# A decoder on one core: where an expert layer's tokens come from, and who makes the marks of the search

**Trace summary.** How to read it: one execution, slowest core, us unless ns; L and a number is a source line. 1 busy time by engine, 2 the same in 40 slices (tenths; PEclk the granted TensorE clock), 3 DMA queues, 4 the chain that set the end, 5 groups by cost and what they waited for, 6 DMA issues and landing times.

```text
span 3580.0 us, 51276 instructions
## 1 busy us (share of the span) xinstructions
PE 2778.1 (78%) x17846; PEld 1920.8 (54%) x17846; DVE 2414.7 (67%) x4090; ACT 1790.6 (50%) x4144; POOL 1433.4 (40%) x943
## 2 busy tenths in 40 slices
PE   4778888888888888877668944788888888738990
PEld 2344455544445555444358933566666666527980
DVE  3999899989989999998476554445455455523336
ACT  3566666656666666665325452244453444423435
POOL 2565555556555555554005552112122121241006
PEclk8789898989889998888669965899999999869995
DMA  2033231233333213332223344333443443334224
GB/s 75 30 65 65 63 67 48 52 62 65 71 62 71 57 43 67 68 56 53 38 79 121 120 144 139 78 85 95 93 101 88 100 98 82 88 107 140 76 70 139
DMA packets 303889, 288.41 MB, mean 81 GB/s; under 512 B 78388, under 2 KB 275140, under 8 KB 300564
## 3 DMA queue, kind: packets, MB, share of 16 engines
q1 hardware_dynamic: 290678, 249.72, 29.0%
q0 software_dynamic: 12960, 35.41, 3.4%
HBM read 197.73 MB, written 87.29 MB: 80 GB/s over the span
## 4 chain that ended last, share of the span: by engine, by line
PE 48%; DVE 28%; issue 6%; ACT 5%; DMA 4%; POOL 3%; SPq 1%; DVEq 0%; POOLq 0%; ACTq 0%
DVE hs L487 9%; PE bank L337 6%; PE bank L183 3%; PE bank L175 3%; DVE nmaxC L508 3%; DVE hs L498 2%; DVE topX L1826 2%; PE bank L1745 2%; PE bank L2201 2%; PE bank L2203 2%; PE bank L2202 2%; PE bank L1639 1%; DVE probsC L513 1%; PE bank L1620 1%; PE bank L377 1%
## 5 line engine op out<-in xcount | busy, mean ns | idle before, releaser
L712 POOL TENSOR_TENSOR hs<-u,b_all 128x1024 f32<-128x1024 f32 x256 | 606.6, 2370 | 547.3 <-DVE hs L487 343.8
L487 DVE TENSOR_TENSOR_SCAN hs<-dA,hs 128x1024 f32<-128x1024 f32 x256 | 678.6, 2651 | 65.1 <-ACT dA L586 43.8
L337 PE MATMUL bank<-hs,ident 128*128 128x512 f32 x1024 | 574.2, 690 | 2.0 <-DVE hs L498 2.0
L586 ACT ACTIVATE dA<-delta,w_A_log 128x255 f32<-128x255 f32 x1024 | 433.7, 505 | 82.3 <-DVE hs L487 81.9
L595 ACT ACTIVATE bank<-bank,nmaxC 128x256 f32<-128x256 f32 x512 | 228.0, 445 | 336.9 <-DVE nmaxC L508 336.6
L498 DVE TENSOR_TENSOR hs<-hs,bank 128x1024 f32<-128x1024 f32 x256 | 312.5, 1221 | 25.4 <-DVE hs L487 0.5
L337 PEld LDWEIGHTS bank<-hs,ident 128*128 128x128 f32 x1024 | 202.8, 220 | 168.8 <-issue 155.1
L330 PE MATMUL bank<-bc,consts 96*128 96x256 bf16 x256 | 77.1, 302 | 165.5 <-DVE hs L498 165.1
L508 DVE TENSOR_REDUCE nmaxC<-bank 128x2 f32<-128x512 f32 x256 | 165.4, 685 | 55.2 <-PE bank L290 55.1
L513 DVE TENSOR_TENSOR probsC<-bank,keepT 128x512 f32<-128x512 f32 x256 | 164.3, 683 | 32.6 <-PE bank L298 32.3
L1826 DVE TENSOR_REDUCE topX<-bank 128x3 f32<-128x384 f32 x256 | 129.9, 551 | 78.6 <-PE bank L1610 78.4
(11 more groups left out here) (457 smaller groups left out, 7736.3 us busy)
## 6 DMA issues: line engine op xcount, KB each, us to landing
b_all<-scratch_b SPq DMA_DIRECT2D x64, 512.0 KB, 3.8
sorted_y<-y_tile SPq DMA_DIRECT2D x141, 128.0 KB, 1.7
scratch_q<-q_parts SPq DMA_DIRECT2D x96, 128.0 KB, 2.0
q_packed<-scratch_q SPq DMA_DIRECT2D x96, 128.0 KB, 4.7
scratch_q<-k_parts SPq DMA_DIRECT2D x96, 128.0 KB, 7.1
k_packed<-scratch_q SPq DMA_DIRECT2D x96, 128.0 KB, 5.1
x_tile<-sorted_x SPq DMA_DIRECT2D x71, 128.0 KB, 2.1
ctxT<-in_ctxT SPq DMA_DIRECT2D x32, 256.0 KB, 6.3
```

The source lines that it names most:

```text
L337: i = nc.tensor.matmul(Y[half].t[:, :], ident[:, :], flat(hs[(g - 1) % 3][:, 2 * half:2 * half + 2, :]), start=state == 0, stop=state == N ...
L487: nc.vector.tensor_tensor_scan(flat(h[:, :, :]), flat(dA[g % 2][:, :, :]), flat(h[:, :, :]), 0.0, ALU.mult, ALU.add).then_inc(S("scanned"), 1)
L586: i = nc.scalar.activation(dA[(g + 1) % 2][:, d, 1:], delta[b % 2][:, d, 1:], ACT.Exp, scale=A[:, d, (g + 1) % NS:(g + 1) % NS + 1])
L712: nc.gpsimd.tensor_tensor(hs[(g + 2) % 3][:, :, :], u[b % 2][:, :, :], b_all[:, (g + 2) % 8, :].unsqueeze(1).broadcast_to([P, DT, T]), ALU ...
```

**Timings so far.**

| what | from the profile, us |
|---|---|
| profiled execution: its own time; its span | 3581.26; 3580.0 |
| second phase, start and routing, 1788 to 1851 | VectorE busy 34.6, TensorE 41.3 of 63 |
| second phase, search, 1851 to 1892 | VectorE busy 41.0, TensorE 20.0 of 41 (granted clock 0.75) |
| second phase, expert loop, 1930 to 2086 | TensorE busy 153.7 of 156 (clock 0.99) |
| third phase, 2190 to 3167 | TensorE busy 797.2, VectorE 467.7 of 977 (clock 0.91) |
| last scatters, blanks, first loads, 3167 to 3200 | TensorE busy 3.3 of 33 |
| VectorE subtraction of 128x512 with GpSimd idle | 0.61 |
| shared expert on ScalarE, one stage: gelu 128x256 twice, three copies 128x512 | 2 x 0.47; 0.63, 0.62, 0.59 |
| GpSimd subtractions of one expert in the fourth phase, 128x1024 | 2.40 + 2.37 |
| gather of the results at the end, 3485 to 3580 | TensorE idle |

**Computes.**

```python
# layer 0: 7 routed experts with biases, and a shared one for every token
sh = gelu(xf @ sw1 + sb1) @ sw2 + sb2
topv, topi = top_k(xf @ gate_w.T + expert_bias, 2); w = softmax(topv)
routed = sum over the two chosen e of  w_e * (gelu(xf @ rw1[e] + rb1[e]) @ rw2[e] + rb2[e])
x = layernorm(x + sh + routed)
...
# layer 1: 8 experts, no biases, hidden width 512
topw, topi = top_k(softmax(xt @ Wg), 2); topw = topw / sum(topw)
out = sum over the two chosen e of  topw_e * (relu(xt @ W1[e]) @ W2[e])
x = layernorm(x + out)
```

**Modification.** In the second phase's search, VectorE makes the marks of eight groups in two operations, and ScalarE multiplies the tile marks by the lane and by the batch tile in five. The logits are computed with the gate as the stationary side, copied out by ScalarE and turned by TensorE one step later; the loads at the start stand in another order, half of the biases are rounded by ScalarE, and the subtractions of the seven routed experts' weights move from GpSimd to VectorE. The third phase ranks and scatters nothing. The fourth phase does the same search as the second, ahead of its loop, and gathers its tiles from the unsorted rows; six experts' weights are made ready before the first gather in GpSimd's order.

```diff
--- before.py
+++ after.py
...
             def vector_marks(self, q):
 
-
-                v, N = nc.vector, self.N
+                at, N = slice(8 * q, 8 * q + 8), self.N
+                dve.wait_ge(self.s("weighed_"), 5 * (q - 1))
                 dve.wait_ge(self.s("found_"), q - 1)
-                for j in range(8):
-                    at = slice(8 * q + j, 8 * q + j + 1)
-                    v.tensor_scalar(self.is_lane[q % 2][:, j, :], self.count_b[:, :], self.lane_f[:, at], None, ALU.is_equal)
-                    v.tensor_scalar(self.of[q % 2][:, j, 0, :], self.count_b[:, 0:N], self.tile_f[:, at], self.lane[:, 0:1], ALU.is_equal, ALU.mult)
-                    i = v.tensor_scalar(self.of[q % 2][:, j, 1, :], self.count_b[:, 0:N], self.tile_f[:, at], self.tile_no[:, at], ALU.is_equal, ALU.mult)
-                i.then_inc(self.s("marked_"), 1)
+                nc.vector.tensor_tensor(self.is_tile[q % 2], self.counting[:, 0:N].unsqueeze(1).broadcast_to([P, 8, N]),
+                                        self.tile_f[:, at].unsqueeze(2).broadcast_to([P, 8, N]), ALU.is_equal).then_inc(self.s("marked_"), 1)
+                nc.vector.tensor_tensor(self.is_lane[q % 2], self.counting[:, :].unsqueeze(1).broadcast_to([P, 8, P]),
+                                        self.lane_f[:, at].unsqueeze(2).broadcast_to([P, 8, P]), ALU.is_equal).then_inc(self.s("marked_"), 1)
+
+            def scalar_marks(self, q):
+
+                act.wait_ge(self.s("place_dma_"), 32)
+                act.wait_ge(self.s("marked_"), 2 * q + 1)
+                act.wait_ge(self.s("found_"), q - 1)
+                of, is_tile = self.of[q % 2], self.is_tile[q % 2]
+                nc.scalar.activation(of[:, :, 0, :], is_tile, ACT.Copy, scale=self.lane[:, 0:1]).then_inc(self.s("weighed_"), 1)
+                for j in range(4):
+                    nc.scalar.activation(of[:, 2 * j:2 * j + 2, 1, :], is_tile[:, 2 * j:2 * j + 2, :], ACT.Copy,
+                                         scale=float(4 * q + j)).then_inc(self.s("weighed_"), 1)
 
             def tensor_find(self, k, q):
 
                 if q == 0:
                     pe.wait_ge(*k.free)
                     k.free = self.s("index_"), 1
-                pe.wait_ge(self.s("marked_"), q + 1)
+                pe.wait_ge(self.s("marked_"), 2 * q + 2)
+                pe.wait_ge(self.s("weighed_"), 5 * q + 5)
...
-                for b in range(BATCH):
-                    yield "l", b
-                    if b % 4 == 3:
-                        yield "c", b // 4
-                        if b < BATCH - 1:
-                            yield "s", b // 4
+                for b in range(BATCH + 1):
+                    if real(b):
+                        yield "l", b
+                    if b % 2 == 0 and b > 0:
+                        yield "t", b // 2 - 1
+                    if b % 4 == 0 and b > 0:
+                        yield "c", b // 4 - 1
+                        if real(b):
+                            yield "s", b // 4 - 1
...
                     if what == "l":
-                        k = LOGITS[i // 4 % 2]
+                        k, at = LOGITS[i // 2 % 2], i % 2 * T
                         pe.wait_ge(S("gate_dma"), 48)
                         pe.wait_ge(S(f"x2_load{i}"), 16)
-                        if i % 4 == 0:
+                        if i % 2 == 0:
                             pe.wait_ge(*k.free)
-                        for tt in range(TT):
-                            for c in range(FT):
-                                at = 8 * (2 * (i % 4) + tt)
-                                m = nc.tensor.matmul(k.t[:, at:at + E0], tokens[:, i, c, tt * P:(tt + 1) * P], gate0[:, c, :],
-                                                     start=c == 0, stop=c == FT - 1)
+                            k.free = S("logits_out"), i // 2 + 1
+                        for c in range(FT):
+                            m = nc.tensor.matmul(k.t[0:E0, at:at + T], gate0[:, c, :], tokens[:, i, c, :], start=c == 0, stop=c == FT - 1)
                         m.then_inc(S("logits_m"), 1)
-                        k.free = S("route_m"), 3 * (i // 4) + 1
+                    if what == "t":
+                        k = CHOICES[i // 2 % 2]
+                        pe.wait_ge(S("logits_out"), i + 1)
+                        if i % 2 == 0:
+                            pe.wait_ge(*k.free)
+                            k.free = S("route_m"), 3 * (i // 2) + 1
+                        for j in range(4):
+                            at = 8 * (4 * (i % 2) + j)
+                            m = nc.tensor.transpose(k.t[:, at:at + E0], logits_T[i % 2][:, j * P:(j + 1) * P], ident[0:E0, 0:E0])
+                        m.then_inc(S("logits_turned"), 1)
...
+                        if i != E0:
+                            low(w2_lo[:, i, :, :], w2_raw[:, w_at[i] % 4, :, :], w2_hi[:, i, :, :], "w2_low0", ("w2_high0", w_at[i] + 1))
+                            low(w1_lo[:, i, :, :], w1_raw[:, w_at[i] % 4, :, :], w1_hi[:, i, :, :], "w1_low0", ("w1_high0", w_at[i] + 1))
...
+                    if what == "marks":
+                        places.scalar_marks(i)
+                    if what == "l" and i % 2:
+                        act.wait_ge(S("logits_m"), i + 1)
+                        act.wait_ge(S("logits_turned"), i // 2 - 1)
+                        nc.scalar.activation(logits_T[i // 2 % 2], LOGITS[i // 2 % 2].t[0:E0, :], ACT.Copy).then_inc(S("logits_out"), 1)
...
                 nc.gpsimd.memset(biases_raw, 0.0).then_inc(S("bias_blank"), 1)
-                for what, i in start():
-                    if what == "w":
-                        n = w_at[i] + 1
-                        pool.wait_ge(S("w1_high0"), n)
-                        nc.gpsimd.tensor_tensor(w1_lo[:, i, :, :], w1_raw[:, w_at[i] % 4, :, :], w1_hi[:, i, :, :].bitcast(FP32), ALU.subtract).then_inc(S("w1_low0"), 1)
-                        pool.wait_ge(S("w2_high0"), n)
-                        nc.gpsimd.tensor_tensor(w2_lo[:, i, :, :], w2_raw[:, w_at[i] % 4, :, :], w2_hi[:, i, :, :].bitcast(FP32), ALU.subtract).then_inc(S("w2_low0"), 1)
+                pool.wait_ge(S("w1_high0"), 1)
+                nc.gpsimd.tensor_tensor(w1_lo[:, E0, :, :], w1_raw[:, 0, :, :], w1_hi[:, E0, :, :].bitcast(FP32), ALU.subtract).then_inc(S("w1_low0"), 1)
+                pool.wait_ge(S("w2_high0"), 1)
+                nc.gpsimd.tensor_tensor(w2_lo[:, E0, :, :], w2_raw[:, 0, :, :], w2_hi[:, E0, :, :].bitcast(FP32), ALU.subtract).then_inc(S("w2_low0"), 1)
 
                 rows_from = scratch_x2.rearrange("b t d -> (b t) d")
                 pool.wait_ge(places.s("index_"), 2)
...
-                load_expert(E0)
+                def load_x2T(b):
+                    nc.sync.dma_start(tokens[:, b, :, :], rows_of(scratch_x2T[b])).then_inc(S(f"x2_load{b}"), 16)
+
                 for dst, src in (gate_load, gbias_load, b1_load):
                     nc.sync.dma_start(dst, src).then_inc(S("gate_dma"), 16)
+                load_x2T(0)
+                load_expert(E0)
+                load_x2T(1)
                 sp.wait_ge(S("bias_blank"), 1)
                 for row in (0, 32):
                     nc.sync.dma_start(biases_raw[row:row + 1], a["biases0"]).then_inc(S("bias_dma"), 16)
-                for b in range(BATCH):
-                    nc.sync.dma_start(tokens[:, b, :, :], rows_of(scratch_x2T[b])).then_inc(S(f"x2_load{b}"), 16)
+                for b in range(2, BATCH):
+                    load_x2T(b)
...
-                    if m == 6 and real(z):
-                        pe.wait_ge(S("zeroed"), 8)
-                        pe.wait_ge(S("route"), 14 * z + 9)
-                        pe.wait_ge(*G[1].free)
-                        k = G[1].t
-                        nc.tensor.matmul(k[:, 0:E1], earlier, both[:, 0, :], start=True, stop=True)
-                        nc.tensor.matmul(k[:, E1:2 * E1], earlier, both[:, 1, :], start=True, stop=False)
-                        nc.tensor.matmul(k[:, E1:2 * E1], ones_r[:, :], both[:, 0, :], start=False, stop=True)
-                        nc.tensor.matmul(k[:, 2 * E1:3 * E1], ones_r[:, :], both[:, 0, :], start=True, stop=False)
-                        nc.tensor.matmul(k[:, 2 * E1:3 * E1], ones_r[:, :], both[:, 1, :], start=False, stop=True).then_inc(S("ranked"), 1)
-                        G[1].free = S("route"), 14 * z + 11
...
-                    dve.wait_ge(sem, 14 * z + 7)
-                    nc.vector.tensor_tensor(picks[:, :, :, :].rearrange("p t k e -> p (t k) e"),
-                                            iota[:, 0:E1].unsqueeze(1).broadcast_to([P, TT * 2, E1]),
-                                            chosen[:, at, :].rearrange("p t k -> p (t k)").unsqueeze(2).broadcast_to([P, TT * 2, E1]),
-                                            ALU.is_equal).then_inc(sem, 1)
-                    dve.wait_ge(sem, 14 * z + 8)
-                    dve.wait_ge(S("ranked"), z)
```

(174 more changed lines are left out.)

91 lines of the change are left out of this document (28 added, 63 removed).

**Predicted.** Each place was bound differently: the search by VectorE, then mostly ScalarE; third phase and expert loop by TensorE. Minus 14, minus 9, zero, minus 6 and minus 7 sum to minus 36: 3543 us, range 3520 to 3566.

**After the run.** The kernel now needs 0.69% less time.

The kernel after took 3561.5 us (median of 10 executions, 3545.03 to 3570.37), the kernel before 3588.43 us beside it (3572.59 to 3595.8). The ratio is 0.9931 with a 95% interval of 0.9911 to 0.9951, or 25 us of 3588 less. The two profiled executions differ by more, 3580.0 and 3543.5 us of span, and 15 us of that stand in the first phase, whose program is the same in both: its last store lands at 1790.5 us before and at 1775.5 us after. So the traces are compared stretch by stretch.

The account below looks back on a forecast made before the run.

Parts of the forecast that it names:

- The search from 41 to 27 us: Second phase, search: few large marking operations replace VectorE's 192 small ones, ScalarE then carries most, some 26 us; minus 14 us.
- The way from the search to the first tile: Second phase, behind the search: GpSimd's last subtraction no longer precedes the gather, most of 10.6 us goes; minus 9 us.
- The routing ahead of the search: Second phase, logits and choice: more matmul columns and extra transposes, but the choice no longer holds up; zero, give or take 5 us.
- The third phase, minus 6: Third phase: 64 scatters, 80 tiny matmuls and the placing leave, TensorE sets the pace; minus 6 of 977 us.
- The fourth phase, minus 7: Fourth phase: starts some 8 us sooner, first tile near 3222, 71 tiles end near 3478 instead of 3485; minus 7 us.
- The strongest way to the other side: Rival: GpSimd-VectorE contention delays fourth phase's first tile to 3245, dearer logits cost 15 us; about 3590 us; slower overall 0.05.
- The dearer logits: Second phase, part of the rival: logits cost 15 us more at a low granted clock.

**Why the forecast landed in its range with two of its terms wrong.**

The main cause of the measured 25 us is the second phase's search. With that phase's part of the change alone the kernel had the whole gain (ratio 0.9936, against 0.9931 for everything), and with the marks alone put back on VectorE the second phase grew from 380.4 to 398.8 us and the ratio went to 0.9983. In the search VectorE had been busy 42.0 of 42.0 us, with 192 small marking operations and a few of the shared expert's; with the marks in 16 large ones and the weighing on ScalarE the search takes 25.3 us. The ranking and scattering that the third phase lost and the search that the fourth gained cancel: with those two alone the ratio was 1.0017.

The prediction was 3543 us, 36 less than the 3578.6 of the kernel before, within 3520 to 3566. Measured was 3561.5, inside the range; the kernel before took 3588.4 beside it, so the gain was 25 by the ratio and not 36. That the sum came this close is in part luck: the search and the third phase came out 13 us better than forecast, which made up for half of the 27 us by which the fourth phase came out worse. Term by term, by stretches of the traces:

- The search from 41 to 27 us, minus 14: it went from 42.0 to 25.3, minus 17. The mechanism was the one named, VectorE's many small operations. VectorE was no longer the limit: it was busy 18.3 of the 25.3 us. ScalarE was to carry most, some 26 us; it was busy 20.6, so neither engine was full, and VectorE waited three times 1.9 us for ScalarE's roundings of the shared expert.
- The way from the search to the first tile, minus 9: 36.4 to 27.8 us, minus 8.6. The shared expert went on filling TensorE (27.1 of 27.8 us), and the gather no longer stood behind GpSimd's last subtraction.
- The routing ahead of the search at zero, give or take 5: 60.0 and 59.7 us.
- The third phase, minus 6: minus 16.5, and 17.6 in the run with the third and fourth phases' part alone. The prediction named what leaves (64 scatters, 80 tiny products, the placing) and said that TensorE sets the pace, but gave no working for the 6. TensorE's busy time there fell by 12.4 us (797.2 to 784.8) and VectorE's by 10.1 (468.4 to 458.3), so twice the term left TensorE alone. Which of the scatters, the small products and their handovers made up the rest was not separated.
- The fourth phase, minus 7: plus 20, and this is the step that failed. It said that no tile starts before the search and six experts' subtractions are through, "near 3222" us, which is 54 us behind the last norm of the trace before, and that 71 tiles then take 256 us. The first product came 72.8 us behind the norm, and the loop took 266.4.

The start was mis-sized because the preparation of six experts' weights and the search were taken at the prices that each has alone. In the order of the engines they held each other up. ScalarE's third group of marks stood behind a rounding that waited 11.7 us for its load, and its seventh behind one that waited 6.1; the first of these loads waited for a raw buffer that GpSimd had not finished with; and GpSimd had first waited 8.3 us for a rounding on VectorE and then spent 8.12 us on a subtraction that takes 2.34 alone, while VectorE made the marks. With two experts prepared early instead of six, first mark to finished index took 17.6 us instead of 37.6, and the first product came at 52.7 us, which is about what had been predicted. The six subtractions as such, the price that the prediction had named, ended only 3 us behind the index. The run with two early also showed the other side: the loop grew to 276.2 us, because the experts then had to be prepared inside it, and the fourth phase fell only from 339.2 to 329.0 us. So about 10 of the 20 us are the order of preparation. About 10 are left with the search ahead of the first tile, where before the rows lay sorted and the first product began 34.4 us behind the norm.

The loop's ten extra microseconds are not TensorE's work, of which it shows 253.4 us in 266.3. TensorE waited 3.8 us for two gathered tiles, behind the last two experts' four subtractions, which ran from 3197 to 3209 us in GpSimd's order with one gather between them. It waited another 4.2 us once, at 3237 us, for VectorE, which had stood 7.2 us for the store of a finished tile (VectorE of the kernel after):

```profile
3235.88 0.42 DVE L2270 COPY y_tile<-bank 128x256 f32<-128x256 f32 x1 [7.19 <-DMA sorted_y<-y_tile]
```

The strongest way to the other side had named two things and put them at about 3590 us; by the prediction's own terms they add up to about 3581 (36 less, 23 for the later tile, 15 for the logits). GpSimd and VectorE holding each other up, with a first tile at 3245, 77 us behind the norm, came close in number (72.8), though the longest waits on the way were ScalarE's for loads. The dearer logits did not come: the last choice ended 45.0 us behind the first phase before and 44.9 after.

**What to carry to other kernels.**

Look for an engine that is busy all through a critical stretch with many small operations, and try few large ones, shared with a second engine: here 192 operations became 16 and 40, and the stretch fell from 42.0 to 25.3 us. Work that is moved out of a long phase to the head of the next lands on the path, where little overlaps it; its price there is the delay of the first tile, not its busy time. Here the third phase became 16.5 us shorter, and the fourth phase's first product came 38.4 us later. When preparation is slipped between steps of a critical chain, follow each engine's order for a step that waits for a load, because it holds up the chain and, through the chain, the load after it.

**What the runs showed of the hardware that was not expected.**

In this kernel VectorE and GpSimd held each other up by whole instructions. While GpSimd subtracted 128x1024 values from 3125.85 and from 3128.33 us (2.52 and 2.34 us), VectorE's operations on eight values a lane took as long as the subtraction beside them, and 0.17 us once GpSimd had stopped (timeline of VectorE of the kernel after):

```profile
3126.09 2.31 DVE L937 TENSOR_SCALAR tiles_if<-x_all 128x8 int32<-128x8 f32 x1
3128.43 2.26 DVE L938 TENSOR_SCALAR tiles_if<-tiles_if 128x8 int32<-128x8 int32 x1
3130.73 0.17 DVE L939 TENSOR_SCALAR tiles_ff<-tiles_if 128x8 f32<-128x8 int32 x1
```

Not every operation is held: beside the subtraction that ran from 3123.23 us for 2.66, VectorE's addition of 128x256 values with one operand in a PSUM bank took 0.42 us, and 0.39 on 128x224 in the second phase with GpSimd idle.

It also works the other way round: the subtraction that took 8.12 us began at 3138.96, as VectorE started a run of marks and roundings that ended at 3144.9, and it ended 2.2 us behind that run, which is nearly its length alone. The Trainium skill says in "SBUF — State Buffer", section "SBUF: two separate sides", that the port pair that the two share is an exclusive lock: a GpSimd operation, or a VectorE operation in a two-port mode or with two SBUF inputs, has it for the whole instruction if it starts first, and the other fully blocks. The durations here agree, with the exception too; the mode of the operations on eight values is in no trace. That GpSimd lost to several VectorE instructions one after another, for about 5.8 us, is what this trace adds.

The first phase, the same program in all six traces, ended between 1775.5 and 1790.5 us. A spread of 15 us in an untouched stretch is more than half of the change's effect, so the spans of two profiled executions could not have measured it; the stretches and the repeated executions could.
